# A gated cross-attention layer: other places in the first row for mask waits, weight sums and ternary tiles

### What is the reference?

```python
def attention(Q, K, V):                       # Q = layernorm(x), K = V = ctx
    scores = einsum('bqd,bkd->bqk', Q @ Wq + bq, K @ Wk + bk) * 0.25
    scores = where(mask == 0, -1e9, scores)   # mask [512, 1601], the same for all rows
    return einsum('bqk,bkd->bqd', softmax(scores), V @ Wv + bv) @ Wo + bo

def ternary(w):                               # value in the forward pass: -1, 0 or 1
    scale = max(mean(abs(w)), 1e-8)
    return clip(round(w / scale), -1, 1)

x = x + tanh(g_xattn) * attention(layernorm(x), ctx, ctx)
h = gelu(layernorm(x) @ ternary(W1).T + b1)   # W1 [1024, 256]
x = x + tanh(g_ffn) * (h @ ternary(W2).T + b2)
```

### Which lines change?

ScalarE no longer waits for all four mask tiles ahead of T0: it waits for tile 0 ahead of T0, tile 1 ahead of T1 and tile 2 ahead of T2. VectorE converts mask tile 3 ahead of the low part of T1, no longer ahead of that of T0. The sum of |W2| moves on ScalarE from key step 5 of the first half to score 15, the last one. S1 moves from key step 1 and S2 from key step 7 to key step 4, together. The ternary tile A0 moves from key step 4 to step 10 of the first half, behind the low parts of X0 and X1 (step 9); A1 from step 7 of the first half to step 1 of the second, A2 from step 3 to 6, A3 from step 8 to 9 of the second half. The work is the same.

```diff
-FIRST_KEY = [{1: ["S1"], 4: ["A0"], 7: ["S2", "A1"],
-              11: ["b0"], 12: ["b1"]},
-             {3: ["A2", "b2"], 5: ["O0", "b3"], 8: ["A3"]}]
+FIRST_KEY = [{4: ["S1", "S2"], 10: ["A0"], 11: ["b0"], 12: ["b1"]},
+             {1: ["A1"], 3: ["b2"], 5: ["O0", "b3"], 6: ["A2"], 9: ["A3"]}]
...
-W1_SUM_AT = 11
-W2_SUM_KEY = 5
+W_SUM_AT = (11, 15)
...
# ScalarE, batch()
-                if at.first:
-                    for t in range(TT):
-                        act.wait_ge(mask_ready[t], 1)
                 for n in range(AHEAD, NS):
                     for name in at.plan["score"][n]:
+                        if at.first and name in ("T0", "T1", "T2"):
+                            act.wait_ge(mask_ready[int(name[1:])], 1)
                         one(at, name)
...
-                    if at.first and n == W1_SUM_AT:
-                        sum_of_weight(0)
+                    if at.first and n in W_SUM_AT:
+                        sum_of_weight(W_SUM_AT.index(n))
...
-                        if at.first and h == 0 and k == W2_SUM_KEY:
-                            sum_of_weight(1)
...
# VectorE, prologue
             mask_to_bias(2)
-            mask_to_bias(3)
...
# VectorE, batch()
                     for name in at.plan["score"][n]:
+                        if at.first and name == "T1":
+                            mask_to_bias(3)
+                        if at.first and name == "T2":
+                            dve.wait_ge(mask_ready[3], 1)
                         one(at, name)
```

### What did one profiled run look like?

One profiled execution on the slowest core, in us unless ns is written; L12 is line 12 of the kernel. 1 busy time (PEld: TensorE's weight loads), 2 busy tenths in 40 slices (PEclk: granted clock), 3 DMA queues, 4 the chain that ended last, 5 costly groups with the idle time before them and its releaser, 6 DMA issues.

```text
span 286.1 us, 5440 instructions
## 1 busy us (share of the span) xinstructions
PE 274.8 (96%) x2012; PEld 266.5 (93%) x2012; DVE 210.1 (73%) x705; ACT 172.8 (60%) x322; POOL 70.3 (25%) x69
## 2 busy tenths in 40 slices
PE   5999899899999999999999999999999999999895
PEld 5999798799899999999999999999999999999894
DVE  3888899988975599797576489797676586445753
ACT  1777868680585986550393987560294987522752
POOL 1030860196210095000101086000102067002010
PEclk9999999999999999999999999999999999999999
DMA  6999415000600245100330164200250130000001
GB/s 190 354 306 376 164 41 190 1 2 0 202 29 2 73 148 195 38 2 0 122 112 2 37 183 144 87 2 1 64 167 2 37 110 2 1 3 0 0 8 67
DMA packets 22738, 24.81 MB, mean 87 GB/s; under 512 B 4020, under 2 KB 18872, under 8 KB 22712
## 3 DMA queue, kind: packets, MB, share of 16 engines
q1 hardware_dynamic: 21624, 24.20, 26.0%
q10 hardware_dynamic: 1088, 0.27, 0.4%
HBM read 22.37 MB, written 2.10 MB: 86 GB/s over the span
## 4 chain that ended last, share of the span: by engine, by line
PE 69%; DVE 10%; ACT 9%; SPq 5%; DMA 3%; issue 3%; DVEq 0%; ACTq 0%
PE acc L709 21%; PE s_ps L518 18%; PE e_ps L518 14%; PE e_ps L513 8%; PE acc L742 6%; ACT e_ps L922 3%; DMA c_raw<-in_ctx_dram 3%; ACT pt_hi L927 3%; SPq L379 2%; DVE pt_lo L1060 1%; ACT probs L842 1%; DVE pt_lo L1294 1%; ACT pt_hi L828 1%; SPq L376 1%; SPq L372 1%
## 5 line engine op out<-in xcount | busy, mean ns | idle before, releaser
L709 PE MATMUL acc<-pt_hi,c_hi 128*128 128x256 f32 (+1 forms) x208 | 61.0, 293 | 0.0
L709 PE MATMUL acc<-pt_hi,c_lo 128*128 128x256 f32 (+1 forms) x208 | 58.7, 282 | 0.0
L709 PE MATMUL acc<-pt_lo,c_hi 128*128 128x256 f32 (+1 forms) x208 | 58.7, 282 | 0.0
L518 PE MATMUL s_ps<-cT_hi,qT_hi 128*128 128x400 f32 (+1 forms) x128 | 47.5, 371 | 1.0 <-DVE cmax L1130 0.9
L1060 DVE TENSOR_TENSOR pt_lo<-e_ps,pt_hi 128x512 fp32r<-128x512 f32 (+1 forms) x64 | 36.9, 586 | 14.4 <-ACT pt_hi L828 13.6
L828 ACT ACTIVATE pt_hi<-e_ps 128x512 fp32r<-128x512 f32 (+1 forms) x64 | 31.6, 509 | 24.2 <-PE e_ps L513 21.8
L457 POOL TENSOR_TENSOR c_lo<-c_raw,c_hi 128x1024 fp32r<-128x1024 f32 (+1 forms) x16 | 31.2, 1984 | 56.5 <-ACT c_hi L850 43.4
L518 PE MATMUL s_ps<-cT_lo,qT_hi 128*128 128x400 f32 (+1 forms) x128 | 44.2, 345 | 0.0
L518 PE MATMUL s_ps<-cT_hi,qT_lo 128*128 128x400 f32 (+1 forms) x128 | 44.2, 345 | 0.0
L1130 DVE CUSTOM_DVE_ANT_0 probs<-s_ps,mbias 128x402 f32<-128x402 f32 (+1 forms) x64 | 36.5, 570 | 6.1 <-issue 6.1
L495 POOL TENSOR_TENSOR xr<-xr,tb 128x256 f32<-128x256 f32 x16 | 11.6, 748 | 116.6 <-DVE xn L1187 116.6
(11 more groups left out here) (142 smaller groups left out, 582.5 us busy)
## 6 DMA issues: line engine op xcount, KB each, us to landing
cT_raw<-in_ctx_turned_dram SPq DMA_DIRECT2D x12, 512.0 KB, 5.6
c_raw<-in_ctx_dram SPq DMA_DIRECT2D x4, 1536.0 KB
xr<-in_x_dram SPq DMA_DIRECT2D x4, 512.0 KB, 4.1
out_dram<-xr SPq DMA_DIRECT2D x7, 256.0 KB, 2.1
mask_i<-in_mask_SxS_ik_dram SPq DMA_DIRECT2D x4, 400.2 KB, 8.2
xl<-in_x_dram SPq DMA_DIRECT2D x3, 512.0 KB, 4.0
w1raw<-in_L_ffn_W_dram SPq DMA_DIRECT2D x1, 1024.0 KB, 10.7
w2raw<-in_L_ffn_W_dram SPq DMA_DIRECT2D x1, 1024.0 KB, 12.8
```

Source lines behind the costliest of these rows:

```text
L518: ins = nc.tensor.matmul(ps, l, r, start=start and i == 0, stop=stop and i == len(parts) - 1)
L709: ins = nc.tensor.matmul(acc[h][:, d * D:(d + 1) * D], l, r, start=k == 0 and d == 0 and i == 0, stop=k == KT - 1 and d == DC - 1 and i == ...
```

### How long did it take before?

| | before |
|---|---|
| median of 3 runs (lowest to highest) | 288.23 us (288.11 to 288.79) |
| the profiled execution: its own time, its span | 287.87 us, 286.1 us |
| TensorE matmul (PE) busy | 274.8 us, 96% of the span |
| VectorE (DVE) busy | 210.1 us, 73% |
| ScalarE (ACT) busy | 172.8 us, 60% |
| GpSimd (POOL) busy | 70.3 us, 25% |
| granted TensorE clock | 9 tenths or more in all 40 slices |
| PE and DVE busy, 34 to 44 us | 9.77 and 9.62 of 10 us |
| PE and DVE busy, 44 to 58 us | 12.54 and 13.58 of 14 us |
| PE and DVE busy, 58 to 72 us | 14.00 and 12.15 of 14 us |
| PE and DVE busy, 100 to 160 us | 59.99 and 46.93 of 60 us |

### Faster or slower?

Run time went up by 0.59%.

The change made the kernel slower: 290.28 us median over 20 executions against 288.50 us for the kernel before, a ratio of 1.0059 (95% interval 1.0042 to 1.0076). The traces show where the time is lost: from N0, the next row's first score, onwards.

What follows compares the result with a forecast made beforehand. From 24 to 76 us TensorE was taken as busiest, with VectorE setting its waits. Later rows staying unchanged, 288.2 us less 0.6 us net at attention's second low part gave 287.6 us, between 286.2 and 288.6.

Steps and rivals of the forecast that it cites:

- 2.6 us gained by the second half's start: First row, first half: three TensorE waits on VectorE of 0.9, 0.6 and 1.1 us go, 2.6 us in all.
- Q1's low part done at 61.5 us and a wait of about 1 us: Next row's start: VectorE ends this low part at 61.5 us; TensorE, there at about 60.6, waits about 1 us.
- A wait costs its own length: Next row's first score: the prediction counted TensorE's wait of about 1 us and named no clock cost behind it.
- 0.6 us net gained at attention's second low part: First row's end: VectorE gains some 1.2 us of idle time at the masks, less new idle time, net 0.6 us.
- A2 and A3, placed ahead of that low part, as the way to a slower time: Behind the second layernorm: two tiles, stretched to 1.8 us each by GpSimd, delay attention's second low part; about 289.2 us.

### Why was the prediction wrong?

The prediction was 287.6 us (286.2 to 288.6), 0.2% faster; measured were 290.28 us, 0.6% slower (1.0042 to 1.0076).

The main cause: two of the moved ternary tiles now delay the low part of Q1 (the next row's queries) on VectorE, TensorE stands idle for 3.2 us in front of N0 (the next row's first score), and the granted clock falls to half behind that. With TensorE kept busy by 25 spare matmuls during the same wait, the time was 1.0015 of the kernel before instead of 1.0059; with the ternary tiles alone at their old places it was 0.9958 (286.59 us). The executions of the changed kernel say the same: the four in which the mean clock was 1.000 took 288.71 to 289.56 us, the twelve with 0.993 or 0.994 took 289.38 to 290.75 us, and the kernel before took 288.50 us. So the wait used up the gain, and the clock made most of the loss.

- **2.6 us gained by the second half's start: right.** TensorE was ready for N0 at 60.8 instead of 63.3 us, 2.5 us sooner; the waits for the first masked scores, ahead of the transpose T9 and for x's low part went, and a new one of 0.2 us came at a later transpose.
- **Q1's low part done at 61.5 us and a wait of about 1 us: the step that failed first, by size.** It ended at 63.85 us, and the wait was 3.2 us. I had priced the moved tiles at 1.2 us each, as they ran at their old place, where GpSimd was idle. At the new one GpSimd makes W2 ternary beside them, and they took 1.7 and 2.4 us. In one execution with GpSimd held back until Q1's low part was done, both took 1.2 us and the wait was 1.2 us, so the 1 us was about right for a VectorE that works alone. I had thought of this stretching for the other two tiles, A2 and A3, not for A0 and A1.
- **A wait costs its own length: the step that was missing.** The fall of the clock was put at nothing, without a reason. The 2.5 us gained cover all but 0.7 us of the 3.2 us. What made the loss is the work behind the wait: from N0's start to the second score's (N1) TensorE took 5.8 instead of 3.3 us in the profiled execution, at a clock of 0.50 for most of it. The busy share stays at 2.00 of 2 us there, and only the granted clock tells it.
- **0.6 us net gained at attention's second low part, the one term of the sum: wrong in sign.** O1, the product that needs this low part, began at 78.28 instead of 75.11 us. With the clock held at 1.00 by the spare matmuls it began at 75.64 us, still 0.5 us later than before and not 0.6 us sooner.
- **A2 and A3, placed ahead of that low part, as the way to a slower time: wrong for this result, real behind it.** O1 waited 0.3 us in the changed kernel, as before, since the slow stretch had given VectorE the time. With TensorE in time at N0 that wait grew to 0.65 us (spare matmuls) and 1.5 us (one tile put back ahead of x's low part).
- **Of the change's parts**, the mask waits and the moved sums are worth 0.4% (0.9933 to 0.9984) by themselves; the tiles' places take away more than that.

On the stretching, the Trainium skill ("SBUF — State Buffer", section "Who interferes with whom") says that a VectorE instruction in a two-port mode contends with GpSimd, that one with two inputs in SBUF contends with a GpSimd instruction that reads SBUF, and that one of the two then holds the shared ports for its whole instruction. The traces agree in part: the second operation of a ternary tile, with two inputs in SBUF, went from 0.75 to 1.19 and 1.06 us beside GpSimd, and the low part of Q1, which reads one of its inputs from PSUM, stayed at 0.74 us. Not every such operation is stretched, though: in the kernel before, the second operation of A2 began at 64.56 us, while GpSimd worked from 63.52 to 65.13 us, and took 0.75 us.

### What carries over to other kernels?

An operation moved to another place has to be priced with what the other engines do there; its time at the old place need not hold. On an almost fully busy TensorE, one long wait can cost more than several short ones of about the same sum (here one of 3.2 us after the change, against five that made 2.9 us before), so look at the granted clock behind every wait of a few microseconds, and fill the wait with spare matmuls if it can't be removed. When an in-order engine's work is moved behind one deadline, list the next deadlines behind it (here Q1's low part, then attention's second low part) and check each.

### What did the runs show of the hardware?

- In the profiled execution of the changed kernel the clock fell inside the idle stretch of 3.2 us (0.69 from 62 to 64 us), stayed low while TensorE worked again (0.50 from 64 to 68 us) and was back at 1.00 from 70 us. 0.50 is the lower of its two levels, 1.2 of 2.4 GHz. Behind another idle stretch, of 2.6 us (GpSimd held back), it fell too: 0.81, then 0.50, then 0.84 in the two-microsecond windows from 76 us on.
- It does not fall alike in every execution. In the 20 of the changed kernel the mean clock was 1.000 in four (288.71 to 289.56 us), 0.993 or 0.994 in twelve (289.38 to 290.75 us) and 0.987 or 0.988 in four (291.03 to 292.63 us). With the tiles at their old places, where the longest wait in the profiled first row is 1.4 us, it was 0.994 in three of ten (287.66 to 288.50 us) and 1.000 in seven (286.30 to 287.97 us); where it fell in those three no trace shows. With one tile put back, where TensorE waited 1.5 us for O1 in the profiled execution, it was 0.999 or 1.000 in all ten.
- The Trainium skill ("TensorE: Matmul & The Clock Gate", section "What's actually happening") describes two states, with the lower as the default and activity as what releases it. The stretches of 0.50, which began inside an idle stretch, and of 1.00 agree.
- VectorE's smallest operations are stretched as well: the sum of 128x4 elements took 0.46 us beside GpSimd and 0.15 us with GpSimd held back.
